# Weights of the causal attention prepared one stage earlier, and the moments of a layer norm split in two, in a two-layer transformer kernel

**Trace summary.** How to read it: one execution, slowest core, us unless ns; L and a number is a source line. 1 busy time by engine, 2 the same in 40 slices (tenths; PEclk the granted TensorE clock), 3 DMA queues, 4 the chain that set the end, 5 groups by cost and what they waited for, 6 DMA issues and landing times. The chain is left out here.

```text
span 1948.2 us, 47149 instructions
## 1 busy us (share of the span) xinstructions
PE 1795.8 (92%) x15172; PEld 1373.1 (70%) x15173; DVE 1581.4 (81%) x3678; ACT 1311.2 (67%) x3629; POOL 417.5 (21%) x671
## 2 busy tenths in 40 slices
PE   5879999999679999999999999999999999979997
PEld 2447777777657777777777777777777777767775
DVE  6885777777888999999999999999999999944445
ACT  1115888888357878878878878778778788733442
POOL 2131222221321121121121221211211211101552
PEclk9996999999679999999999999999999999989999
DMA  2006000000221211211211211211112112131224
GB/s 61 1 26 79 1 0 0 0 0 0 87 55 31 49 34 27 51 30 27 51 30 27 51 30 27 51 30 37 41 30 47 34 27 49 24 93 31 73 67 146
DMA packets 74742, 75.76 MB, mean 39 GB/s; under 512 B 15289, under 2 KB 67138, under 8 KB 70466
## 3 DMA queue, kind: packets, MB, share of 16 engines
q1 hardware_dynamic: 70338, 66.07, 15.1%
q0 software_dynamic: 4352, 9.05, 1.3%
HBM read 22.25 MB, written 18.25 MB: 21 GB/s over the span
## 5 line engine op out<-in xcount | busy, mean ns | idle before, releaser
L1288 DVE TENSOR_REDUCE smin<-psum 128x1 f32<-128x1024 f32 (+7 forms) x512 | 384.1, 750 | 28.4 <-PE psum L1157 24.1
L1370 ACT ACTIVATE prob_long<-psum,smin 128x1024 f32<-128x1024 f32 (+3 forms) x256 | 244.2, 954 | 178.5 <-DVE smin L1288 175.4
L1155 PE MATMUL psum<-ks,qs 128*128 128x512 f32 (+3 forms) x768 | 296.6, 386 | 13.0 <-ACT prob_long L1370 11.4
L1156 PE MATMUL psum<-ksw,qs 128*128 128x512 f32 (+3 forms) x768 | 257.7, 348 | 0.0
L659 ACT ACTIVATE prob<-psum,smin 128x128 f32<-128x128 f32 x512 | 182.7, 385 | 89.9 <-DVE smin L608 89.9
L1166 PE MATMUL psum<-ident,prob_long 128*128 128x128 f32 x1664 | 228.7, 276 | 1.2 <-ACT probT_long L1379 1.2
L806 POOL CAST ws<-wkh 128x128 fp32r<-128x128 f32 x33 | 9.7, 294 | 871.6 <-PE psum L1105 871.5
L1180 PE MATMUL psum<-probT_long,v 128*64 128x256 f32 (+1 forms) x1792 | 193.9, 367 | 0.4 <-ACT probT_long L1379 0.2
L1166 PEld LDWEIGHTS psum<-ident,prob_long 128*128 128x128 f32 x1664 | 178.3, 141 | 12.2 <-issue 10.8
L1155 PEld LDWEIGHTS psum<-ks,qs 128*128 128x128 f32 x768 | 145.5, 189 | 53.5 <-ACT prob_long L1370 33.9
L1296 DVE TENSOR_SCALAR prob_long<-prob_long,recip 128x1024 f32<-128x1024 f32 (+3 forms) x256 | 175.6, 686 | 9.0
(11 more groups left out here) (253 smaller groups left out, 4032.7 us busy)
## 6 DMA issues: line engine op xcount, KB each, us to landing
ksw<-ks SPq DMA_DIRECT2D x66, 512.0 KB, 5.4
rows_of_slots<-zero SPq DMA_DIRECT2D x9, 528.0 KB, 8.4
xg<-rows_of_slots SPq DMA_DIRECT2D x18, 264.0 KB, 2.7
rows<-rows_of_tokens SPq DMA_DIRECT2D x64, 64.0 KB, 4.8
yg<-results_of_tokens SPq DMA_DIRECT2D x16, 256.0 KB, 4.2
rows_of_tokens<-xn SPq DMA_DIRECT2D x8, 256.0 KB, 2.3
out_x<-x SPq DMA_DIRECT2D x8, 256.0 KB, 3.0
results_of_tokens<-ys,dest POOLq DMA_INDIRECT x72
```

Source lines behind the costliest of these rows:

```text
L1155: nc.tensor.matmul(bS[j % 2][:, o:e], qs[:, u, h, q], ks[:, u, h, o:e], start=True, stop=False, skip_group_check=True)
L1156: nc.tensor.matmul(bS[j % 2][:, o:e], qs[:, u, h, q], ksw[:, u, h, o:e], start=False, stop=(e < n), skip_group_check=True)
L1288: nc.vector.tensor_reduce(smin[:, j:j + 1], bS[j % 2][:, 0:(qt + 1) * P], AX.X, ALU.min).then_inc(smin_ready, 1)
L1370: nc.scalar.activation(prob[j % 2][:, j % NP // 2, 0:n], bS[j % 2][:, 0:n], ACT.Exp, bias=smin[:, j:j + 1], scale=-1.0, accum_out=sums[:, ...
```

**Old kernel.**

| what | value |
|---|---|
| time, median of 3 runs | 1952.36 us (1950.21 to 1953.33) |
| the profiled execution: time, span | 1949.94 us, 1948.2 us |
| local attention | from about 139 to 501.5 us of the span |
| norm and router stage | 501.6 to 537.8 us |
| busy, 486 to 492 us: PE, DVE, ACT | 6.00, 4.69, 4.51 us of 6 |
| busy, 507 to 519 us: PE, DVE, ACT, POOL | 6.25, 10.57, 3.15, 10.72 us of 12 |
| TensorE's granted clock, 501.6 to 503, 503 to 505, 505 to 507 us | 1.00, 0.84, 0.50 of full |
| the same, 507 to 560, 560 to 570, 570 to 580 us | 0.50, 0.88, 1.00 of full |
| last matmul of the local attention; first of the norm | ends 500.65; starts 506.98 us |
| GpSimd's last work in the local attention | ends 474.7 us |

**Task.**

```python
xn = layernorm(x)
x = x + L0_attn(xn) + L0_ffn(xn)      # local attention, 16 heads, and top-2 experts
xn = layernorm(x)                     # the second norm
x = x + L1_attn(xn) + L1_ffn(xn)      # causal attention, router and experts

def layernorm(x, eps=1e-5):
    m, v = mean(x, -1), var(x, -1)
    return (x - m) / sqrt(v + eps)

def L1_attn(x):
    q, k, v = einsum('bsd,hqd->bhsq', x, w_q), einsum(..., w_k), einsum(..., w_v)
    weights = softmax(where(causal, -inf, q @ k.T) / sqrt(64))
    return (weights @ v) @ w_o.T
```

**Modification.** The four weight tiles and the vectors of the moments now live across both layers. The four loads of the weights are issued at the start of the local attention, and GpSimd scales and splits w_q and w_k there, behind its own work for the 32 tiles. VectorE makes the moments of tiles 0 to 27 at the head of the first slot behind the last tile of the local attention, and those of tiles 28 to 31 in the norm stage, behind the second step's normalisation.

```diff
+def emit_moments_of(nc, chain, m, first, last):
+    ts = slice(first, last)
+    emit_moments(nc, chain, m.st[:, ts, :], m.mean[:, ts], m.rstd[:, ts], (m.nt0[:, ts], m.nt1[:, ts], m.nt2[:, ts]))
...
 def local_attention: @block.sync
+            sp.dma_start(wraw[:, 0], io["w_qT"].rearrange("d (n q) -> d n q", q=P)).then_inc(wraw_in, 16)
+            sp.dma_start(wraw[:, 1], io["w_kT"].rearrange("d (n q) -> d n q", q=P)).then_inc(wraw_in, 16)
+            sp.dma_start(m.wvT[:], io["w_vT"].rearrange("d (n q) -> d n q", q=P)).then_inc(w_other, 16)
+            sp.dma_start(m.woT[:], io["w_oT"].rearrange("(n f) d -> f n d", f=P)).then_inc(w_other, 16)
+            sp.wait_ge(w_other, 2 * 16)
...
 @block.gpsimd
             steps(pool, NT, step)
+            pool.wait_ge(wraw_in, 2 * 16)
+            for w, high, low, scale in parts:
+                if scale != 1.0:
+                    nc.gpsimd.tensor_scalar(wraw[:, w], wraw[:, w], scale, None, ALU.mult).then_inc(w_scaled, 1)
+                    pool.wait_ge(w_scaled, 1)
+                nc.gpsimd.tensor_copy(high[:], wraw[:, w]).then_inc(w_high, 1)
+                pool.wait_ge(w_high, w + 1)
+                nc.gpsimd.tensor_tensor(low[:], wraw[:, w], high[:].bitcast(F32), ALU.subtract).then_inc(w_low, 1)
+            pool.wait_ge(w_low, 2)
...
 @block.vector
+            moments = Chain(dve, moments_own)
+
             def slot(it, u, g):
+                if isinstance(it, int) and it == NT and g == 0:
+                    emit_moments_of(nc, moments, m, 0, NT - CH)
                 if g == 3 and live(it - 2):
                     dve.wait_ge(x_done, it - 1)
...
 def norm1_router: the same loads and the same split are taken out; @block.vector
             chain = Chain(dve, own)
-            emit_moments(nc, chain, m.st, mean[:], rstd[:], (nt0[:], nt1[:], nt2[:]))
-            chain.start(0)
             dve.wait_ge(w_in, 2 * 16)
...
             for it in range(NC_):
                 for t in range(CH):
                     n = it * CH + t
-                    last = nc.vector.tensor_scalar(xn[:, n, :], core.x[:, n, :], mean[:, n:n + 1], rstd[:, n:n + 1], ALU.subtract, ALU.mult)
+                    last = nc.vector.tensor_scalar(xn[:, n, :], core.x[:, n, :], m.mean[:, n:n + 1], m.rstd[:, n:n + 1], ALU.subtract, ALU.mult)
                 last.then_inc(norm_done, 1)
+                if it == 1:
+                    emit_moments_of(nc, chain, m, NT - CH, NT)
+                    chain.start(0)
                 if it > 0:
                     low_part(it - 1)
```

More of the change, by code:

```diff
@@ L537, in local_attention @@
          gexp_done, gpn_ready, gpT_done, gpT_ready, s_done, smin_ready, exp_done, recip_ready, p_ready, pT_done, pT_out, o_done,
-         oT_ready, y_done, x_done) = sems(
+         oT_ready, y_done, x_done, moments_own) = sems(
             nc, ctx, "own vg_done vg_spread vgw_done vgw_out front v_done vp_ready sg_done gs_ready "
             "gexp_done gpn_ready gpT_done gpT_ready s_done smin_ready exp_done recip_ready p_ready pT_done pT_out o_done "
-            "oT_ready y_done x_done")
+            "oT_ready y_done x_done moments_own")
         bS, bP, bO, bV, bG, bY = core.bank[0:2], core.bank[2:4], core.bank[4], core.bank[5], core.bank[6], core.bank[7]
         FRONT = 4
+        wraw = sb("wraw", [P, 2, H1 // 2, P])
+        (wraw_in, w_other, w_scaled, w_high, w_low) = sems(nc, ctx, "wraw_in w_other w_scaled w_high w_low")
+        parts = ((0, m.wqh, m.wql, -float(D1) ** -0.5), (1, m.wkh, m.wkl, 1.0))
         zero = sb("zero", [P, 8, ROW]); spare = sb("spare", [P, BLOCKS, ROW - C], I32)
@@ L819, in norm1_router @@
         rw = sb("rw", [P, E]); eb = sb("eb", [P, E])
-        mean = sb("mean1", [P, NT]); rstd = sb("rstd1", [P, NT])
-        nt0 = sb("nt10", [P, NT]); nt1 = sb("nt11", [P, NT]); nt2 = sb("nt12", [P, NT])
         xn = sb("xn1", [P, NT, C])
         xs = sb("xs1", [P, 2, CH * P])
-        wraw = sb("wraw", [P, 2, H1 // 2, P])
         causf = sb("causf", [P, P]); earlier = sb("earlier", [P, P])
@@ L827, in norm1_router @@
         top = sb("top1", [P, NT, 8]); idx = sb("idx1", [P, NT, 8], U32)
-        (w_in, wraw_in, w_other, w_scaled, w_high, w_low, pool_own, own, norm_done, turned, xs_ready, xh_out, xl_out, logits_done,
+        (w_in, pool_own, own, norm_done, turned, xs_ready, xh_out, xl_out, logits_done,
          logits_out, xn_stored) = sems(
-            nc, ctx, "w1_in wraw_in w_other w_scaled w_high w_low pool_own1 own1 norm_done1 turned1 xs_ready1 xh_out xl_out logits_done1 "
+            nc, ctx, "w1_in pool_own1 own1 norm_done1 turned1 xs_ready1 xh_out xl_out logits_done1 "
             "logits_out1 xn_stored")
-        parts = ((0, m.wqh, m.wql, -float(D1) ** -0.5), (1, m.wkh, m.wkl, 1.0))
         bT, bG = core.bank[0:2], core.bank[2:4]
@@ L840, in _ @@
             sp.dma_start(eb[:], bc(io["expert_bias"], 0, P)).then_inc(w_in, 16)
[L841 to L844, removed]
             for c in range(NC_):
@@ L848, in _ @@
                              xn[:, c * CH:(c + 1) * CH, :]).then_inc(xn_stored, 16)
-            sp.wait_ge(w_other, 2 * 16)
             sp.wait_ge(xn_stored, 16 * NC_)
@@ L867, in _ @@
             nc.gpsimd.tensor_copy(m.earlier[:], earlier[:])
[L868 to L876, removed]
             pool.wait_ge(xl_out, S // (CH * P))
@@ L1816, in program @@
         m.st = ctx.enter_context(nc.sbuf_tensor("st", [P, NT, 6], F32))
+        m.mean, m.rstd, m.nt0, m.nt1, m.nt2 = [ctx.enter_context(nc.sbuf_tensor(n, [P, NT], F32)) for n in ("mean1", "rstd1", "nt10", "nt11", "nt12")]
         m.xnd = nc.dram_tensor("rows_of_tokens", (T, C), F32, kind="Internal").ap()
@@ L1819, in program @@
         m.yt = nc.dram_tensor("results_of_tokens", (2 * T + BLOCKS * P, C), F32, kind="Internal").ap()
+        cw = ctx.enter_context(ExitStack())
+        m.wqh, m.wql, m.wkh, m.wkl = [cw.enter_context(nc.sbuf_tensor(n, [P, H1 // 2, P], F32R)) for n in ("wqh", "wql", "wkh", "wkl")]
+        m.wvT, m.woT = [cw.enter_context(nc.sbuf_tensor(n, [P, H1 // 2, P], F32)) for n in ("wvT", "woT")]
         with ExitStack() as c0:
@@ L1848, in program @@
             c2 = c1.enter_context(ExitStack())
-            m.wqh, m.wql, m.wkh, m.wkl = [c2.enter_context(nc.sbuf_tensor(n, [P, H1 // 2, P], F32R)) for n in ("wqh", "wql", "wkh", "wkl")]
-            m.wvT, m.woT = [c2.enter_context(nc.sbuf_tensor(n, [P, H1 // 2, P], F32)) for n in ("wvT", "woT")]
             m.ws = c2.enter_context(nc.sbuf_tensor("ws", [P, 4, P], F32R))
```

**Effect.** New time over old: 1.0018, so close to no change.

| | before | after |
|---|---|---|
| median of 20 runs each | 1952.18 us (1948.37 to 1955.23) | 1954.90 us (1951.95 to 1959.78) |
| ratio, 95% interval | | 1.0018 (1.0010 to 1.0025) |
| span of the profiled execution | 1948.2 us | 1952.0 us |

By the ratio over all runs the change makes the kernel slower by 0.18%, about 3.5 us (interval 2.0 to 4.9 us; the two medians alone are 2.7 us apart). That is inside the 0.2% that counted as no change in the forecast, though the interval reaches a little past it.

What follows compares the result with a forecast made beforehand. Bound by a short chain: last local-attention tile drains, engines meet, VectorE paces the norm and router stage. 4.1 + 1 - 4.1 + 3.4 + 2.3 - 4.3 - 0.8 + 0.5 = +2.1 us, 1954.5 us, range 1949 to 1959.5.

Steps and rivals of the forecast that it cites:

- split beside the local attention: Local attention: GpSimd's moved weight split meets tensor_tensor work in one format, hardly slowed there by GpSimd's own; +0.5 us.
- moments ahead of the last normalisation: Head of the first slot behind the last tile: moments delay the normalisation that TensorE, ScalarE and projection await; +4.1 us.
- drain at half clock: End of the local attention: TensorE's pause grows to over 4 us, so its last matmuls may run at half clock; +1 us.
- start of the norm stage: moments gone, bias wait laid open: Norm stage start: moments gone, -4.1 us; bias load, landing 3.0 us after issue, no longer behind them, +3.4 us.
- chain for the last four tiles: Norm stage: second chain of moments, about +3.7 us, of which 1.4 fills VectorE's wait for the first copy; +2.3 us.
- third group of four normalisations and its subtraction, without the split beside them: Norm stage: without GpSimd's split, four normalisations fall from 4.55 to 1.10 us, one subtraction from 1.52 to 0.68; -4.3 us.
- staging copies beside later groups, to the end of the stage: Norm stage: two later groups still collide with GpSimd's staging copies; perhaps -0.8 us between them.
- moved moments do not leave the path: Local attention's end into norm stage: moments stay on the critical chain, 4.1 us whatever the number of tiles.
- the gain is contention with GpSimd: Norm stage: what is gained is VectorE's contention with GpSimd, -4.3 us from the split and perhaps -0.8 from staging copies.
- The rival, an earlier return of the clock: First projections: half clock until about 561 us ends some 10 us earlier, giving up to 5 us, 1948 us; faster 0.14.

**Why the prediction was right, and which of its terms were not.**

The main cause of the measured outcome, 1954.9 us after 1952.2 and a ratio of 1.0018, is that two effects pull against each other and the loss is the larger. The seam below is the stretch from a GpSimd copy late in the local attention to VectorE's first operation of the causal attention. Moving the weights' load and split out of the norm stage gains: that half alone shortened the seam by 3.0 us and gave 1948.1 us beside 1951.1, ratio 0.9986. Moving the moments loses more: on top of the moved weights it lengthened the seam by 6.55 us, and alone, by 8.7 us, with 1960.3 us and ratio 1.0044. The two halves taken alone add up to 5.7 us and not to the 3.5 of the whole, because with GpSimd's split still in the norm stage the second chain of moments ran beside it and two of its small operations took 1.04 and 1.02 us instead of 0.17.

The moments lose because they stand, in program order, ahead of the last tile's last normalisation, for which the whole drain of the local attention waits. With the same moments one slot later, behind that normalisation, the seam was 5.0 us shorter and the changed kernel took 1948.9 us, ratio 0.9987. That was still 1.55 us more at the seam than with the moments left in the norm stage.

The terms, counted from that GpSimd copy in the profiles before and after; the first and second rows divide the later start of the last normalisation (4.88 us) by the profile with the weights alone moved:

| term | forecast, us | measured, us |
|---|---|---|
| split beside the local attention | +0.5 | +1.13 |
| moments ahead of the last normalisation | +4.1 | +3.75 |
| drain at half clock | +1.0 | +2.40 |
| start of the norm stage: moments gone, bias wait laid open | -4.1 + 3.4 = -0.7 | -1.17 |
| chain for the last four tiles | +2.3 | +1.82 |
| third group of four normalisations and its subtraction, without the split beside them | -4.3 | -4.29 |
| staging copies beside later groups, to the end of the stage | -0.8 | +0.16 |
| sum to TensorE's first matmul of the causal attention | +2.1 | +3.80 |
| clock in its first heads, in one execution | open | -1.57 |

The time forecast, 1954.5 us, came nearer to the measured 1954.9 than the terms did, and that is in part luck. The split, the half clock and the staging copies came out 3.0 us worse than forecast together, and the moved moments, the start of the norm stage and the second chain 1.3 us better.

**That moved moments do not leave the path.** Right. The forecast gave the chain 4.1 us whatever the number of tiles; it took 4.1 us for 32 tiles, 3.7 for 28 and 3.3 for 4 (514.64 to 517.87), since each of its small operations waits for the one before. So cutting it in two makes two chains of nearly the old length. The second is partly hidden: VectorE had waited 1.36 us for ScalarE's copy at that place.

**That the drain would run at half clock.** Right in kind, too small in size: +1.0 was forecast, 2.40 measured. TensorE had nothing from 498.34 to 502.45 us, the granted clock was 0.91 in 500 to 502 and 0.50 from 502 to 508, and the 64 value matmuls took 1.94 us instead of 1.10. The drain, from the start of the last normalisation to the start of the last add to x, took 7.02 us instead of 4.62. With 17 matmuls whose result nobody reads put into that pause the clock stayed at 1.00 and the drain took 4.62 us again; the kernel took 1952.7 us, ratio 1.0003. The forecast had +1.0 as an estimate without a sum. That is about the loss up to the first of the drain's two adds (3.18 us instead of 2.12, so 1.06); from there to the last add another 1.34 us were lost (3.84 instead of 2.50). The Trainium skill, TensorE: Matmul & The Clock Gate, section "Part 1: The HAM clock gate (the "warmup" mystery)", says that a hardware block sets the clock by how busy the array has lately been; by that rule a wait that VectorE causes is paid twice by TensorE. These traces agree: 0.50 behind the pause of 4.1 us, 1.00 with the pause filled.

**That the bias wait would come to light.** Right. VectorE waited 3.24 us for the load at the start of the norm stage; in the kernel before, the load's 3.0 us from issue to landing had passed behind the moments. With the load issued one stage earlier the first normalised tile came 2.94 us sooner and the kernel took 1950.3 us, ratio 0.9992.

**That the gain is contention with GpSimd.** Right, and near where it was read from rows: beside the split, and then without it, four normalisations fell from 4.55 to 1.11 us and the subtraction from 1.52 to 0.69. Two terms beside it failed. The staging copies were to collide less (-0.8) but did not (+0.16): the fifth group of four normalisations fell from 1.96 to 1.10 us while the fourth rose from 2.06 to 3.13. GpSimd, no longer busy with the split, stages at once when its input is there, and its staging operation of 2.34 us began at 521.27, the fourth group at 521.33. And the moved split cost 1.13 us instead of 0.5, as a normalisation of 0.69 us took 2.38 beside GpSimd's 2.40 us subtraction. The forecast had taken its low price from the kernel before, where the normalisation took 0.74 us beside GpSimd's own tensor_tensor (1.48 us); there VectorE had started 0.16 us ahead, while here GpSimd had started 0.57 us ahead. The Trainium skill, SBUF — State Buffer, section "SBUF: two separate sides", says that VectorE and GpSimd take a shared pair of ports by an exclusive lock, held for a whole instruction, and counts VectorE operations with two SBUF inputs among those that need it while GpSimd reads SBUF. The 2.38 us agree with it; a subtraction of 0.69 us that ran beside a GpSimd tensor_scalar in the kernel before, begun 1.2 us earlier, does not.

**The rival, an earlier return of the clock.** The forecast's way to a faster kernel was that the clock, at half up to about 561 us, comes back some 10 us earlier. It did not come back for good: that was at about 562 us in both kernels, though one began the causal attention 4.6 us later. But in the profiled execution of the kernel after, it was full from 546 to about 549.7 us as well, where it had been half, and the stretch from the first matmul of the causal attention to GpSimd's third staging there was 73.55 us instead of 75.12. No run shows that the change brings this. Four variants of the changed kernel (the moments one slot later, 28 and 17 unread matmuls, the bias early), profiled once each, were at 0.50 there and took 74.67 to 75.17 us. Nor do the 20 runs decide it: +3.80 and +3.80 - 1.57 = +2.2 both lie in their interval of 2.0 to 4.9 us. What sets the moment of return stays open.

The spans of the two profiled executions differ by 3.8 us: +3.80 at the seam, -1.57 in the first heads, +0.76 ahead of the GpSimd copy from which the seam is counted, and the +0.81 that is left, behind. The last two are of the size of the difference between two executions.

**What to carry to other kernels.**

In the drain of a software pipeline an engine's program order is the critical path: work taken "into the last slots" belongs behind the last operation that others wait for. Here one slot was worth 5.0 us at the seam (ratio 1.0018 against 0.9987). Before moving work off the start of a stage, look for what it had hidden there (here a 4 KB load, 2.9 us), and remember that a chain of dependent small operations costs by its number of links far more than by its data (4.1 us for 32 tiles, 3.3 for 4), so cutting it in two can nearly double it. A pause of TensorE is priced by the wait and, where it is long enough for the clock to fall, by the matmuls behind it at half clock: the 4.1 us pause cost another 2.40 us, while with the moments one slot later a pause of 1.54 us left the clock full.

**What was not expected of the hardware.**

- A float32 matmul of 128x128 with both operands the identity showed as two records of 0.115 us each at full clock (28 of them: 56 records, 6.42 us), so that filler work must be sized from a row and not from its count.
- Operations of VectorE on 128x4 elements, 0.17 us each, took 1.04 and 1.02 us when they began within 0.04 us of a GpSimd tensor_scalar (2.79 us) and a cast (1.04 us). Those between them ran at 0.16 to 0.17 us beside the rest of the same tensor_scalar.
- The granted clock came back to full in the middle of nearly idle stretches: 0.88 in 508 to 510 us and 0.97 in 510 to 512 of the kernel after, while TensorE was busy for 0.70 us of the four. It had worked almost without a break from 502.45 to 508.7 us, at half clock to 508.
